# A recommender tower's cross layers: how layers 1 and 2 are multiplied, the order of their steps, and who turns the weights

### What is the reference?

```python
x = e                                  # (512, 32, 16): rows of 32 tables, gathered by ids
h = x0 = x
for i in range(3):                     # 128 outputs each; W0 (128, 1024), W1 and W2 (128, 2048)
    z = (x0[:, :, None, :] * h[:, None, :, :]).reshape(B, F * G, E)
    y = relu(einsum('oc,bce->boe', W[i], z) + b[i])
    if i != 2: x_keep, h = y[:, :64], y[:, 64:]
    else:      x_keep = y
    xs.append(x_keep)
z = sum(concatenate(xs, axis=1), axis=2)          # over the 16 components
h = relu(concatenate([z, dense_ctx], 1) @ W_top1 + b_top1)
h = relu(h @ W_top2 + b_top2)
y = h @ W_top3
```

### What was edited?

All 256 pairs of layers 1 and 2 are multiplied unsplit. Layer 0 stays split, with the subtraction on GpSimd for every chunk but the first. Within an iteration the groups of layers 1 and 2 alternate. There are five slots of products and three of split pairs; the scratch tensor has a place for every chunk, the gathered rows four slots and `x_t` two. The host passes the weights turned (the transposes of W0, W1 and W2 on TensorE go, with their copies and splits for layers 1 and 2). The loop over pairs of iterations is unrolled in all engines. `load_pair` takes two contiguous runs of rows instead of every second row. In each iteration the queue of SyncE first stores the x of chunk c+2, and then takes the loads.

```diff
-Z_SLOTS, PAIR_SLOTS = 3, 5
+Z_SLOTS, PAIR_SLOTS, X_SLOTS = 5, 3, 4
...
-HANDS = {0: "tp tp tp tp  pp tp vv tp", 1: "tp tp tp tp  tp tp vv tp",
-         13: "tp tp tp tp  pp tp pp tp", 14: "tp tp tp tp  pp tp pp tp", 15: "tp pv tp pv  tp pv tp pv"}
+TURN = ((1, 0), (2, 0), (1, 1), (2, 1), (0, 0), (1, 2), (1, 3), (2, 2), (2, 3))   # (layer, group)
+OF = {0: 1, 1: 0, 2: -1}                                                           # chunk - c
 def hands(c, layer, k):
     if layer == 0:
-        return "vector", "vector"
-    return [ENGINES[by] for by in HANDS.get(c, HANDS[c % 2]).split()[...]]
+        return ("vector", "vector") if c < 0 else ("pool", "pool")
+    return "tensor", "tensor"
...
+            after = at + (2 if pair.layer == 0 else 1)     # when TensorE takes a split pair
...
-                src = x_dram[c % 2, 2 * GROUP * k:2 * GROUP * (k + 1), :].rearrange("(t a) n -> a t n", a=2)
                 for a in range(2):
+                    rows = x_dram[c, ROT * a + GROUP * k:ROT * a + GROUP * (k + 1), :]
...
+            for c, steps in enumerate(PLAN):               # SyncE
+                if c + 2 < CHUNKS:
+                    store_x(c + 2)                         # waits for x_copied of chunk c+2
+                for step in steps:
+                    if step.layer == 0 and c + 2 < CHUNKS:
+                        wait_made(sp, step)
+                        sp.wait_ge(last_made, c + 2)
+                        load_x0(c + 2)
+                    if step.layer == 2 and c + 1 < CHUNKS:
+                        wait_made(sp, step)
+                        load_pair(c + 1, step.k)
...
+            for c, steps in enumerate(PLAN):               # ScalarE
+                for n, step in enumerate(steps):
+                    if c >= 1 and n == 1:
+                        layer_out(1, c - 1)
+                    if c >= 2 and n == 2:
+                        layer_out(2, c - 2)
+                    if step.layer == 0:
+                        squares(step.chunk)
+                        if c + 2 < CHUNKS:
+                            copy_x(c + 2)
+                    for pair in step.by("vector", "pool"):
+                        wait_made(act, step)
+                        high_part(pair)
+                    if n == len(steps) - 1 and c + 1 < CHUNKS:
+                        layer_out(0, c + 1)
...
-            for u in range(W_LOTS):                        # TensorE, before the first chunk
-                if u == X_LOT:
-                    turn_x(0, None)
...
-                for i, tile in enumerate(tiles):
-                    op = nc.tensor.transpose(w_bank[u % 2][:, i * P:(i + 1) * P], tile, ident[:])
...
+            turn_x(0)
+            pe.wait_ge(w_ready, 2)
...
+    for i in (1, 2):                                       # host
+        w = np.asarray(inputs[f"L0_rec_W{i}"]).reshape(P, 2, TILES, HALF)
+        arrays[f"W{i}"] = w.transpose(1, 3, 2, 0).reshape(P, -1)
```

More of the change, by code:

```diff
@@ L117, in step @@
         return Step(layer, chunk, k, pairs[0].group, tuple(pairs))
[L119 to L124, removed]
@@ L125, in plan @@
-    return start, iterations
[L128 to L138, removed]
@@ L141 @@
-START, PLAN = plan()
-BEHIND, LEFT = lateness()
-AWAITED = (PLAN[0][0], PLAN[1][0])
-BY_GROUP = {step.group: step for steps in PLAN for step in steps} | {0: START}
+    start = step(-1, 0, 0, 0)
+    iterations = [[step(c, layer, c + OF[layer], k) for layer, k in TURN if 0 <= c + OF[layer] < CHUNKS]
+                  for c in range(CHUNKS + 1)]
+    return start, iterations
+START, PLAN = plan()
+STEPS = {(step.layer, step.chunk, step.k): step for steps in PLAN for step in steps} | {(0, 0, 0): START}
@@ L147, with behind @@
+BY_GROUP = {step.group: step for step in STEPS.values()}
+def behind():
+    places = [(c, n) for c, steps in enumerate(PLAN) for n in range(len(steps))]
+    due = {place: [] for place in [*places, "left"]}
+    for at, (c, n) in enumerate(places):
+        for pair in PLAN[c][n].by("vector", "pool"):
+            after = at + (2 if pair.layer == 0 else 1)
+            due[places[after] if after < len(places) else "left"].append(pair)
+    return due
+BEHIND = behind()
 ORDER = list(START.pairs)
-for steps, behind in zip(PLAN, BEHIND):
-    for step, pairs in zip(steps, behind):
-        ORDER += step.by("tensor") + pairs
@@ L151 @@
-ORDER += LEFT
+for c, steps in enumerate(PLAN):
+    for n, step in enumerate(steps):
+        ORDER += step.by("tensor") + BEHIND[c, n]
+ORDER += BEHIND["left"]
 OPENS = {(pair.layer, pair.chunk): pair for pair in reversed(ORDER)}
 CLOSES = {(pair.layer, pair.chunk): pair for pair in ORDER}
[L156 to L159, removed]
@@ L162 @@
[L162 to L179, removed]
@@ L182 @@
[L182 to L193, removed]
@@ L269, in dlrm_tower @@
         hid1_high, hid1_low = [parts[:, 1:3].rearrange("p s i n -> p (s i) n") for parts in (z_high, z_low)]
[L271 to L277, removed]
+        acc = [psum("acc0"), psum("acc1"), psum("acc2")]
         h1 = psum("h1")
@@ L316, in acc_of @@
[L316 to L331, removed]
-            with eng.Fori(0, TURNS) as turn:
-                iteration(FIRST, turn)
-                iteration(FIRST + 1, turn)
-            for c in range(FIRST + 2 * TURNS, CHUNKS + 1):
-                iteration(c, None)
+        half_result, result_ready, out_stored = sem("half_result"), sem("result_ready"), sem("out_stored")
@@ L338, in products_of, with slot_of, wait_made @@
+        def slot_of(pair):
+            return pair.split % PAIR_SLOTS
         def products_of(pair):
             return z[:, pair.group % Z_SLOTS, 2 * pair.i:2 * pair.i + 2]
+        def wait_made(eng, step):
+            eng.wait_ge(z_made, step.group)
         block = ctx.enter_context(nc.Block())
@@ L426, in _ @@
[L426 to L434 removed]
+                                 rows.unsqueeze(0).to_broadcast([HALF, GROUP, N])).then_inc(xp_here[c % 2][k], 16)
@@ L480, in iteration @@
                                                 ALU.subtract).then_inc(low_pool, 1)
-                    if c + AHEAD < CHUNKS:
-                        upto = GATHERED[c > 0][n]
-                        for j in range(gathers, upto):
-                            gather(c + AHEAD, j)
-                        gathers = upto
-            all_iterations(pool, iteration)
+                    if n == 0 and ahead < CHUNKS:
+                        for j in range(GATHERS):
+                            gather(ahead, j)
@@ L575, in sum_components @@
-            def sum_components(chunk, turn, kept, total, ready, made):
-                dve.wait_ge(ready, at(chunk + 1, 1, turn))
-                first = chunk * ROWS if turn is None else turn * (2 * ROWS) + chunk * ROWS
-                nc.vector.tensor_reduce(total[:, bass.ds(first, ROWS)], kept.rearrange("p (e b) -> p b e", b=ROWS),
-                                        AX.X, ALU.add).then_inc(made, 1)
-            def iteration(c, turn):
-                last = len(PLAN[c]) - 1
-                for n, step in enumerate(PLAN[c]):
-                    free_slot(step, turn)
-                    (products if step.layer else products0)(step, turn)
-                    for pair in BEHIND[c][n]:
-                        if pair.by == "vector":
-                            low_part(pair, turn)
-                    if n == (3 if c == 1 else 1) and c >= 1:
-                        sum_components(c - 1, turn, kept01[:, (c - 1) % 2], sum01, kept1_out, sum01_made)
-                    if n == last and c >= 2:
-                        sum_components(c - 2, turn, kept2[:], sum2, kept2_out, sum2_made)
@@ new lines, in _ @@
+            dve.wait_ge(start_here[0], 16)
+            for j in range(GROUP):
+                dve.wait_ge(start_here[1 + j], 16)
+                nc.vector.tensor_tensor(z[:, 0, j], x_rep[:], x_rot[:, j, :], ALU.mult).then_inc(start_made, 1)
+            for pair in START.pairs:
+                low_part(pair)
+            square_parts(0)
+            for c, steps in enumerate(PLAN):
+                for n, step in enumerate(steps):
+                    free_slot(step)
+                    (products if step.layer else products0)(step)
+                    for pair in BEHIND[c, n]:
+                        if pair.by == "vector":
+                            low_part(pair)
+                    if step.layer == 0:
+                        square_parts(step.chunk)
+                    if c >= 1 and n == 2:
+                        sum_components(c - 1, kept01[:, (c - 1) % 2], sum01, kept_out[1], sum01_made)
+                    if c >= 2 and n == 3:
+                        sum_components(c - 2, kept2[:], sum2, kept_out[2], sum2_made)
+                if c == 1:
+                    dve.wait_ge(dense_rounded, 1)
+                    nc.vector.scalar_tensor_tensor(
+                        out=dense_parts[:], in0=dense_high[:].bitcast(F32), scalar=signs[0:COPIES * EMBED, 2:3],
```

(131 more changed lines are left out.)

462 lines of the change are left out of this document (141 added, 321 removed).

### What does the profiler show before the change?

The page is one execution under the profiler, slowest core; times in us unless marked ns, Lnnn a source line. Parts: engine busy times, 40 slices in busy tenths (PEclk is TensorE's granted clock), DMA queues, the critical chain, the costliest instruction groups (busy, mean ns, idle before and its releaser), DMA issues.

```text
span 601.1 us, 5736 instructions
## 1 busy us (share of the span) xinstructions
PE 504.6 (84%) x1681; PEld 313.2 (52%) x1681; DVE 462.6 (77%) x288; ACT 307.8 (51%) x387; POOL 474.9 (79%) x271
## 2 busy tenths in 40 slices
PE   1467779789897889789887999788978979889898
PEld 1335446455554556455544555454645547556566
DVE  1478487687968888787968887887958896899982
ACT  2353555463727355554627354554628364564554
POOL 5785679698987989788888989798879988698830
PEclk9997999899999999999999999999999998989999
DMA  7679959496895949496986949495977959291200
GB/s 233 162 195 208 213 153 237 83 242 131 160 220 114 246 88 241 86 247 117 195 184 133 244 88 245 87 245 103 218 155 146 235 105 245 65 208 33 77 1 0
DMA packets 71262, 96.02 MB, mean 160 GB/s; under 512 B 24480, under 2 KB 27424, under 8 KB 70992
## 3 DMA queue, kind: packets, MB, share of 16 engines
q1 hardware_dynamic: 65136, 94.62, 70.2%
q0 software_dynamic: 4096, 1.06, 1.6%
q10 hardware_dynamic: 2016, 0.17, 0.3%
HBM read 93.72 MB, written 2.10 MB: 159 GB/s over the span
## 4 chain that ended last, share of the span: by engine, by line
POOL 47%; issue 19%; DVE 11%; DMA 9%; PE 6%; ACT 1%; SPq 1%; POOLq 0%; DVEq 0%
POOL z_low L478 31%; POOL gathered L451 15%; DMA x_pair<-x_scratch 7%; DVE z L557 6%; PE acc L863 3%; DVE z_low L566 2%; DVE z L542 2%; DMA x_rot<-x_scratch 1%; ACT z_high L698 1%; DVE zl_parts L571 1%; PE acc L843 1%; PE acc L881 1%; SPq L386 1%; DMA x_scratch<-x_t 0%; POOL rows_now L444 0%
## 5 line engine op out<-in xcount | busy, mean ns | idle before, releaser
L478 POOL TENSOR_TENSOR z_low<-z,z_high 128x1024 fp32r<-128x1024 f32 x126 | 317.7, 2540 | 66.1 <-ACT z_high L698 63.8
L698 ACT ACTIVATE z_high<-z 128x1024 fp32r<-128x1024 f32 x188 | 194.1, 1055 | 245.7 <-DVE z L557 225.9
L557 DVE TENSOR_TENSOR z<-h,x_pair 128x2048 f32<-128x2048 f32 (+1 forms) x66 | 145.2, 2221 | 76.6 <-DMA x_pair<-x_scratch 61.6
L843 PE MATMUL acc<-z,w_direct 128*128 128x512 f32 x384 | 185.0, 604 | 21.4 <-DVE z L557 21.3
L863 PE MATMUL acc<-z_high,w_high 128*128 128x512 f32 x312 | 120.7, 468 | 37.3 <-POOL z_low L478 34.1
L451 POOL DMA_INDIRECT gathered<-in_table,rows_now x104 | 130.7, 1257 | 26.2 <-issue 25.8
L843 PEld LDWEIGHTS acc<-z,w_direct 128*128 128x128 f32 x384 | 70.4, 190 | 84.9 <-issue 49.5
L863 PEld LDWEIGHTS acc<-z_high,w_high 128*128 128x128 f32 x312 | 55.1, 191 | 96.2 <-POOL z_low L478 67.9
L863 PE MATMUL acc<-z_high,w_low 128*128 128x512 f32 x312 | 98.9, 399 | 0.0
L863 PE MATMUL acc<-z_low,w_high 128*128 128x512 f32 x312 | 98.5, 398 | 0.0
L557 DVE TENSOR_TENSOR z<-h_odd,x_pair 128x2048 f32<-128x2048 f32 x32 | 72.9, 2282 | 16.5 <-POOL z_low L478 16.5
(11 more groups left out here) (145 smaller groups left out, 276.0 us busy)
## 6 DMA issues: line engine op xcount, KB each, us to landing
x_pair<-x_scratch SPq DMA_DIRECT2D x128, 512.0 KB, 11.7
x_rot<-x_scratch SPq DMA_DIRECT2D x64, 256.0 KB, 9.0
x_rep<-x_scratch SPq DMA_DIRECT2D x16, 256.0 KB, 8.8
x_pair<-in_W SPq DMA_DIRECT2D x2, 1024.0 KB, 9.2
x_scratch<-x_t SPq DMA_DIRECT2D x32, 64.0 KB, 2.1
gathered<-in_table,rows_now POOLq DMA_INDIRECT x104, 8.0
x_pair<-in_W SPq DMA_DIRECT2D x2, 512.0 KB, 4.8
x_pair<-in_W_top SPq DMA_DIRECT2D x2, 512.0 KB, 4.1
```

The lines of the kernel that those rows point to most:

```text
L478: nc.gpsimd.tensor_tensor(z_low[:, slot_of(pair.split)], products_of(pair), z_high[:, slot_of(pair.split)].bitcast(F32), ALU.subtract).the ...
L557: nc.vector.tensor_tensor(z[:, step.group % Z_SLOTS, first:end], h[:].unsqueeze(1).to_broadcast([P, end - first, N]), x_pair[:, chunk % 2, ...
L698: nc.scalar.activation(z_high[:, slot_of(pair.split)], products_of(pair), ACT.Copy).then_inc(high_made, 1)
L843: op = nc.tensor.matmul(acc[:], w_direct[:, first + i], products_of(pair)[:, i], start=i == 0 and pair is OPENS[pair.layer, pair.chunk], s ...
```

### How fast was the old version?

| | us |
|---|---|
| time, median of three runs | 615.71 |
| the three runs | 615.71, 610.09, 617.40 |
| span of the profiled execution | 601.1 |
| PE busy | 504.6 (84%) |
| VectorE busy | 462.6 (77%) |
| GpSimd busy | 474.9 (79%) |
| ScalarE busy | 307.8 (51%) |
| one VectorE product of 128x2048 (L557), mean | 2.22 |
| one GpSimd subtraction of 128x1024 (L478), mean | 2.54 |
| one VectorE reduction (L579), mean | 1.05 |
| PE idle until GpSimd's z_low was there (L863) | 34.1 |
| share of the chain that ended last: GpSimd's z_low, GpSimd's gathers | 31%, 15% |

### What was expected?

The prediction took TensorE as the bound: 16 x 30.7 = 491 us plus 7, 6 and 6 gives 510 instead of 527; with 9 saved ahead, 26 us less, span near 575, time 588 us, 568 to 612 for 8 times in 10.

### Did it help?

The edit saved 6.6% of the run time.

The kernel takes 574.66 us (median of 4 runs, 570.22 to 580.91) against 614.63 us before: 0.934 of it, with an interval of 0.930 to 0.938, 40 us less. The run of 580.91 us, in which the granted clock was lower than in the others (0.958), is in the median but not in the ratio, which compares undisturbed runs alone. The profiled execution took 571.28 us, with a span of 569.1 us.

A forecast was written before the change was run, and what follows sets the result against it.

The forecast's parts named there:

- TensorE becomes the bound, at 30.7 us a chunk: Steady state: TensorE's own work per chunk grows from about 27.5 to 30.7 us with all pairs unsplit, and becomes the bound.
- What goes is the wait on the hand-over through GpSimd: Steady state: the wait through VectorE, ScalarE and GpSimd's subtraction goes; GpSimd needs 15 us per chunk, VectorE 23 us.
- alternating steps give the layers' outputs time to return: Within an iteration: each layer's output has two groups, 6.9 us, to come back as products.
- DMA needs 26 us of 31 per chunk and fits: Steady state: DMA, at 0.78 of 33 us, needs 26 us a chunk and fits under 31.
- 527 us from the first split matmuls to the top layers, 510 after: Main stretch, from layer 0's first matmuls at 53.7 us to the top layers at 580.9: 510 us instead of 527.
- 19 us on top of TensorE's work of 491 us: Main stretch: 7 us first-chunk latencies, 6 crowded DMA and lower clock early, 6 small waits, added to 16 x 30.7.
- 8.9 us saved ahead of it: Before the main stretch: the 8.9 us the turned x waited behind the weights' transposes go.
- A span of 575 us: Whole kernel: 17 us saved in the main stretch plus 9 ahead of it, 26 us, give a span near 575.
- A time of 588 us, 13 above the span: Whole kernel: predicted time of 588 us, beside a span near 575.
- The rival, SyncE's queue blocked until mid-iteration: Loads: x_pair comes late, TensorE idles 4 us more per chunk, about 645 us; slower by over 2% given 0.11.

### Why was the prediction right, and where it was wrong?

The kernel got 6.6% faster (614.63 to 574.66 us, ratio 0.930 to 0.938). The main cause is the order of the steps: with layers 1 and 2 back in two blocks and everything else of the change kept, the kernel takes 614.65 us, and the loads of x_pair hold 41% of the chain that ended last. In that order a chunk's four groups of x_pair are wanted in a row right after their loads were released; the loads bring a group every 4.2 to 4.7 us where TensorE needs one every 3.44 us, and the DMA engines then stand still for 9 us. With those loads cut to 5/8 of their bytes the same old order takes 570.0 us. The unsplit pairs are the second half: in the kernel before, the light loads bring 591.1 us, and there VectorE and GpSimd (182 of 200 us busy) hold TensorE at 178. In the old order with full loads, all-unsplit gives 613 to 615 us, next to nothing; so each half needs the other. That the new order needs the unsplit pairs is shown less well: with the old mix in it the kernel took 742.5 us, in one run, and with VectorE's and GpSimd's instructions longer too.

| | mixed pairs | all unsplit |
|---|---|---|
| old order, full loads | 612 to 615 us (before) | 614.65 us |
| old order, loads of 5/8 | 591.1 us | 570.0 us |
| new order, full loads | 742.5 us (one run) | 574.7 us |

(The columns also differ in the host's weights, the unrolled loop and the buffers.)

- *TensorE becomes the bound, at 30.7 us a chunk.* Right: it is busy all 200 us from 300 to 500 us, and from its first unsplit matmul to the top layers it takes 496.1 us, 31.0 a chunk. The 1.72 us of an unsplit pair and 1.39 us of a split pair carried over. Of full float32, the Trainium skill, "FP8 and Floating Point Precision", section "TensorE Precision Notes", says that it takes four passes through the array. The trace agrees nearly: 0.86 us for such a matmul against 0.23 us for one in float32r.
- *What goes is the wait on the hand-over through GpSimd, and alternating steps give the layers' outputs time to return.* This is the step that failed. The wait on GpSimd does go, but behind it stood the loads, so that removing it alone gained nothing (614.65 us). Alternation pays by spreading the uses of a chunk's loaded groups over 16 us; the loads themselves still go out in one burst (within 8 us). The time in which a layer's output h returns cost nothing even in the old order: with the light loads TensorE is busy 200 of 200 us there.
- *DMA needs 26 us of 31 per chunk and fits.* The mean was right (0.84 busy after) and said nothing of the burst: with the old order the share is 0.70 and TensorE starves.
- *527 us from the first split matmuls to the top layers, 510 after.* Misread: the matmuls at 53.7 us were those of layer 0 of the second chunk. The first ran at 35.4 us, so that the stretch was 545.5 us. After, it is 518.3 us (30.5 to 548.8): the gain is 27 us and not 17.
- *19 us on top of TensorE's work of 491 us: 7 for the first chunk's latencies, 12 for a crowded start and small waits.* It was 27 us. From the first split to the first unsplit matmul it took 22.1 us, with 3.2 us of work at full rate, so 19 in place of 7; TensorE's results reached ScalarE up to 13 us after the matmuls' recorded start. Behind it TensorE is idle for only 6.7 us up to the top layers, in place of 12.
- *8.9 us saved ahead of it, as the turned x waited behind the weights.* Misread too: that row is chunk 1's x. Chunk 0's was turned at 16.35 us before and at 15.87 after. The first split matmul did come 4.9 us earlier (30.51 in place of 35.39), since before, ScalarE's rounding of the first products (33.02 us) stood behind its copy of chunk 1's x (32.85 us).
- *What the prediction did not have: the late results.* In the profiled executions the first unsplit matmul came at 52.65 us after, and at 41.96 before. With GpSimd's gathers of chunk 2 held back until chunk 1's x was turned it came at 37.8 us, and the kernel took 568.55 us. That the change makes the front longer is not shown: with the light loads in the kernel before, which first differ at 67 us, it came at 50.52 us.
- *A span of 575 us.* The span was 569.1, close by luck: two readings that were wrong the opposite ways partly cancel. The first split matmul was expected at 44.8 us (53.7 less 8.9) and came at 30.5, and the stretch behind it was 8 us longer than the 510 expected.
- *A time of 588 us, 13 above the span.* By the prediction's own terms 615.7 less 26 is 589.7. The 14.6 us between time and span compared two different executions: of one and the same execution, time and span differ by 2.2 us after, and by 1.8 to 1.9 us in seven executions of the kernel before, whose spans were 608.6 to 613.0 us. The profiled execution of before, at 601.1 us, was a short one. So the time came 13 us below 588, and most of that is this offset.
- *The rival, SyncE's queue blocked until mid-iteration, with TensorE idle 4 us more per chunk and 645 us.* (16 times 4 us on 588 is 652.) The queue does stand still, from 312.6 to 334.0 us for one, and it does no harm: VectorE waits 0.7 us for x_pair in all.

### What carries over to other kernels?

A mean DMA share does not show a burst: look at when a buffer is freed and when each part of its successor is wanted, and compare the bytes that must land between the two with what the DMA engines bring in that time. Steps of other work between the uses of a load give it that time, even where the loads stay in one burst. Where two limits stand close behind each other, lifting one shows nothing; lighten each in turn, and in the old and the new kernel, before crediting either. Take a time minus a span only from one execution, and check which chunk a row belongs to before a stretch is measured from it. Look at the front of more than one execution before a difference there is put down to a change.

### What did the runs show of the hardware?

- TensorE's results reached the waiting engine 12 to 16 us after the matmuls' recorded start (34.0 to 46.5 us with the relus put first, 33.3 to 48.9 us with the dummy transposes held back) while GpSimd issued gathers every 1.25 us. With the gathers held it was 0.3 us. In seven of eight executions of the new program with the gathers running, the last such wait ended 3.8 to 4.6 us after the first run of gathers. In the kernel before GpSimd gathered at the same time, and the relu followed the last split matmul of 38.5 us at 39.2 us; so the gathers do not always bring the stall. That there is none without them rests on one profiled execution. Whether TensorE itself was late or only its signal, the trace does not tell.
- With the mix put back in the new order, layer 0's product on VectorE, both of whose inputs lie in SBUF, took 5.97 us on average beside GpSimd's subtractions, and 2.28 us in the kernel after; the products with h, which lies in PSUM, stayed at 2.28. The Trainium skill, "SBUF — State Buffer", section "SBUF: two separate sides", says that VectorE with two SBUF inputs and a reading GpSimd lock each other out of a shared port for a whole instruction. The trace of this run agrees: such a product, recorded from 312.18 to 318.94 us, ended 2.2 us after GpSimd's row of four subtractions did (316.78 us).
